# A rewritten order of steps for the middle and last batches of an attention and expert kernel

**Profile.** The page is one execution under the profiler, slowest core; times in us unless marked ns, Lnnn a source line. Parts: engine busy times, 40 slices in busy tenths (PEclk is TensorE's granted clock), DMA queues, the critical chain, the costliest instruction groups (busy, mean ns, idle before and its releaser), DMA issues.

```text
span 3196.4 us, 58506 instructions
## 1 busy us (share of the span) xinstructions
PE 3010.5 (94%) x18752; PEld 1401.2 (44%) x18752; DVE 2729.6 (85%) x8449; ACT 1816.4 (57%) x4125; POOL 1059.3 (33%) x1295
## 2 busy tenths in 40 slices
...
DMA packets 136930, 143.84 MB, mean 45 GB/s; under 512 B 29080, under 2 KB 111280, under 8 KB 136368
## 3 DMA queue, kind: packets, MB, share of 16 engines
...
## 4 chain that ended last, share of the span: by engine, by line
PE 71%; DVE 15%; issue 6%; SPq 4%; DMA 2%; ACT 1%; POOL 0%; DVEq 0%; ACTq 0%; POOLq 0%
PE bank L1071 25%; PE attend L1167 14%; PE bank L1128 9%; PE scores L1145 8%; PE bank L1108 5%; DVE bank L919 3%; PE bank L1191 3%; DVE maxima L922 3%; PE bank L1117 2%; DMA x_in<-in_x 2%; SPq L639 2%; PE bank L1175 2%; DVE picked L1024 1%; SPq L649 1%; PE bank L1182 1%
## 5 line engine op out<-in xcount | busy, mean ns | idle before, releaser
L790 ACT ACTIVATE weights<-scores 128x512 f32<-128x512 f32 (+3 forms) x3072 | 1332.8, 491 | 941.5 <-PE scores L1145 937.7
L919 DVE CUSTOM_DVE_ANT_0 bank<-bank,far_q 128x128 f32<-128x128 f32 (+3 forms) x2048 | 956.3, 516 | 120.0 <-PE bank L1128 107.6
L709 POOL TENSOR_SCALAR_AFFINE_SELECT weights<-weights 128x512 f32<-128x512 f32 x512 | 324.2, 636 | 1151.5 <-ACT weights L790 1151.5
L922 DVE TENSOR_REDUCE maxima<-bank 128x1 f32<-128x512 f32 x1024 | 645.9, 681 | 65.3 <-PE bank L1128 62.5
L1167 PE MATMUL attend<-weights,values 128*32 128x512 f32 (+3 forms) x6144 | 669.6, 521 | 0.1
L1128 PE MATMUL bank<-k_stack,q_stack 48*128 48x512 f16 (+3 forms) x3072 | 596.9, 340 | 60.0 <-DVE maxima L922 24.5
L1145 PE MATMUL scores<-q_stack,k_stack 51*128 51x512 f16 (+3 forms) x3072 | 556.0, 336 | 22.7 <-ACT weights L790 13.5
L1128 PEld LDWEIGHTS bank<-k_stack,q_stack 48*128 48x128 f16 x3072 | 179.8, 94 | 548.6 <-issue 337.2
L1071 PE MATMUL bank<-wexp_hi,zT_hi 128*128 128x512 f32 x1024 | 367.3, 440 | 0.4
L1145 PEld LDWEIGHTS scores<-q_stack,k_stack 51*128 51x128 f16 x3072 | 159.7, 94 | 419.1 <-ACT weights L790 230.0
L1045 DVE SCALAR_TENSOR_TENSOR z<-bank,picked,z 128x256 f32<-128x256 f32 x512 | 247.5, 483 | 94.6 <-PE bank L1071 82.7
...
## 6 DMA issues: line engine op xcount, KB each, us to landing
parts_scratch<-parts SPq DMA_DIRECT2D x128, 256.0 KB, 2.1
q_stack<-parts_scratch SPq DMA_DIRECT2D x384, 64.0 KB, 2.3
k_stack<-parts_scratch SPq DMA_DIRECT2D x384, 64.0 KB, 2.2
...
q_stack<-lowrows SPq DMA_DIRECT2D x384, 4.0 KB, 1.7
...
```

What stands on the lines that cost most here:

```text
L709: pool.affine_select(out=block, in_=block, compare_op=ALU.is_ge, fill=no_weight, base=0, pattern=[[0, QUAD], [1, P]], channel_multiplier=- ...
L790: act.activation(weights[:, n % NW, hh, c0:CH], st[(QUAD * n + hh) % NS][:, c0:CH], ACT.Exp, scale=DH ** -0.5).then_inc(S["weights_ready"], 1)
L919: dve.tensor_tensor_reduce(out=b[:, 0:w], in0=b[:, 0:w], in1=far_q[:, CH - w:CH], scale=1.0, scalar=-SENTINEL, op0=ALU.add, op1=ALU.max, a ...
L922: dve.tensor_reduce(dst, b[:, 0:w], AX.X, ALU.max).then_inc(fr, 1)
```

**Old kernel.**

| | before |
|---|---|
| median of three runs | 3225.46 us |
| profiled execution: time, span | 3198.11 us, 3196.4 us |
| TensorE busy | 3010.5 us (94%) |
| VectorE busy | 2729.6 us (85%) |
| ScalarE, GpSimd busy | 1816.4 us (57%), 1059.3 us (33%) |
| mean granted TensorE clock | 0.961 of full speed |

**Computes.**

```python
# x: (16, 1024, 256); 16 heads of 16; 8 experts, the best 2 weighted
def attn(x):
    q, k, v = split(x @ W_qkv)                 # heads, then rope on q and k
    att = einsum('bhtd,bhsd->bhts', q, k) / sqrt(16) + causal_mask
    y = einsum('bhts,bhsd->bhtd', softmax(att), v)
    return y.reshape(B, T, 256) @ W_o
def ffn(x):
    gate = softmax(x @ Wg + bg)                # top 2 of 8, renormalised
    y = einsum('bsi,eoi->bseo', x, We) + be
    return einsum('bseo,bse->bso', y, gate_sparse)
x = layernorm(x + attn(x))
x = layernorm(x + ffn(x))
```

**Change tried.** Both tables are rewritten. Every step of the old tables is in the new ones. Beside that, an expert step's VectorE part now waits for the bias step of its own pair of tiles (`t // 2`) where it waited for the second one. Of MIDDLE, rows 0 to 14 are shown, and some of the later ones; LAST has the same order without the next batch's steps.

```diff
 MIDDLE = steps("""
-XL.0 B.0.0.0 B.0.0.1
-ST.0.0 ST.0.1 PV.46 B.0.0.2 B.0.0.3 ST.0.2 ST.0.3 XL.1 B.0.1.0 B.0.1.1 PV.47 YE.3.1 B.0.1.2 B.0.1.3 XT.0 B.0.2.0
-  B.0.2.1
-ST.1.0 ST.1.1 XR.1 YT.3.1 B.0.2.2 B.0.2.3 VCOPY.3 MC.3 ST.1.2 ST.1.3 XT.1 XR.0 LOAD.0 MASK.0
-ST.2.0 ST.2.1 B.0.3.0 B.0.3.1 PV.0 ST.2.2 ST.2.3 B.0.3.2 B.0.3.3 XL.2 MASK.2 QK.0.0 MASK.1
-ST.3.0 ST.3.1 B.0.4.0 B.0.4.1 XT.2 ST.3.2 ST.3.3 B.0.4.2 B.0.4.3 MASK.3 PV.1 XL.3
-ST.4.0 ST.4.1 B.0.5.0 B.0.5.1 XT.3 ST.4.2 ST.4.3 B.0.5.2 B.0.5.3 PV.2 B.0.6.0 B.0.6.1 HT.0.1 HT.0.0 ROPE.0.0
-  PV.3 YE.0.0 MT.3
-ST.5.0 ST.5.1 B.1.0.0 B.1.0.1 WO.0.0 ST.5.2 ST.5.3 B.0.6.2 B.0.6.3 CAST.0.0 WO.0.1 HT.1.0 QK.0.1 B.0.7.0 B.0.7.1
-ST.6.0 ST.6.1 R1.0 HT.1.1 B.0.7.2 B.0.7.3 ROPE.0.1 ST.6.2 ST.6.3 PV.4 B.0.8.0 B.0.8.1 B.1.0.2 B.1.0.3
...
-ST.12.0 ST.12.1 MASK.11 B.1.2.2 B.1.2.3 PV.10 PV.11 ST.12.2 ST.12.3 QK.0.2 GA.0
-ST.13.0 ST.13.1 MASK.12 QK.0.3 ROPE.0.2 YE.0.1 ST.13.2 ST.13.3 MASK.13 GB.0 B.1.3.0 B.1.3.1 WO.1.1
-ST.14.0 ST.14.1 GT.0 ST.14.2 ST.14.3 MASK.14 B.1.3.2 B.1.3.3 PV.12
...
-ST.22.0 ST.22.1 B.2.0.2 B.2.0.3 MOE.0.2.1 B.2.1.0 B.2.1.1 ST.22.2 ST.22.3 MOE.0.2.2
-ST.23.0 ST.23.1 B.2.1.2 B.2.1.3 MOE.0.2.3 B.1.10.2 B.1.10.3 MASK.22 ST.23.2 ST.23.3 PV.21 LOAD.2
...
+XL.0
+ST.0.0 ST.0.1 B.0.0.0 B.0.0.1 PV.46 XL.1 PV.47 B.0.0.2 B.0.0.3 YE.3.1 ST.0.2 ST.0.3 B.0.1.0 B.0.1.1 B.0.1.2
+  B.0.1.3
+ST.1.0 ST.1.1 XT.0 B.0.2.0 B.0.2.1 ST.1.2 ST.1.3 XR.1 YT.3.1 XT.1 MC.3
+ST.2.0 ST.2.1 XL.2 B.0.2.2 B.0.2.3 MASK.0 PV.0 XR.0 MASK.1 B.0.3.0 B.0.3.1 ST.2.2 ST.2.3 PV.1
+ST.3.0 ST.3.1 B.0.3.2 B.0.3.3 QK.0.0 XT.2 B.0.4.0 B.0.4.1 MASK.2 ST.3.2 ST.3.3 VCOPY.3 PV.2 B.0.4.2 B.0.4.3 XL.3
+ST.4.0 ST.4.1 XT.3 MASK.3 QK.0.1 LOAD.0 ROPE.0.0 HT.0.1 MT.3 HT.0.0 ST.4.2 ST.4.3 B.0.5.0 B.0.5.1 PV.3 B.0.5.2
+  B.0.5.3
+ST.5.0 ST.5.1 ROPE.0.1 WO.0.0 B.1.0.0 B.1.0.1 YE.0.0 ST.5.2 ST.5.3 WO.0.1 HT.1.0 R1.0 HT.1.1
+ST.6.0 ST.6.1 B.1.0.2 B.1.0.3 PV.4 CAST.0.0 B.1.1.0 B.1.1.1 ST.6.2 ST.6.3 B.0.6.0 B.0.6.1 PV.5 CAST.0.1
+ST.7.0 ST.7.1 B.1.1.2 B.1.1.3 N1A.0 WO.1.0 QK.0.2 B.0.6.2 B.0.6.3 ROPE.0.2 ST.7.2 ST.7.3 YT.0.0 ZT.0.0 ZT.0.1
+  QK.0.3
+ST.8.0 ST.8.1 B.1.2.0 B.1.2.1 PV.6 ST.8.2 ST.8.3 CAST.0.2 B.0.7.0 B.0.7.1 GL.0 ROPE.0.3
+ST.9.0 ST.9.1 B.0.7.2 B.0.7.3 PV.7 B.1.2.2 B.1.2.3 ST.9.2 ST.9.3 GLT.0 GA.0 GB.0 QK.1.0
+ST.10.0 ST.10.1 B.0.8.0 B.0.8.1 MASK.8 WO.1.1 ST.10.2 ST.10.3 PV.8 MASK.9
+ST.11.0 ST.11.1 B.0.8.2 B.0.8.3 PV.9 ST.11.2 ST.11.3 B.0.9.0 B.0.9.1 GT.0 MASK.10 MASK.11
...
+ST.22.0 ST.22.1 MASK.20 YT.1.0 B.2.2.0 B.2.2.1 ST.22.2 ST.22.3 PV.20 MASK.21
+ST.23.0 ST.23.1 CAST.1.1 B.1.8.0 B.1.8.1 MASK.22 PV.21 B.2.2.2 B.2.2.3 ST.23.2 ST.23.3 B.2.3.0 B.2.3.1
...
                 elif kind == "MOE":
                     g, t, ch = a
                     filled(dve, c, step)
-                    emptied(dve, c, ("BE", g, 1) if ch == 0 else ("MOE", g, t, ch - 1))
+                    emptied(dve, c, ("BE", g, t // 2) if ch == 0 else ("MOE", g, t, ch - 1))
```

More of the change, by code:

```diff
@@ L183 @@
-ST.10.0 ST.10.1 PV.8 B.1.1.2 B.1.1.3 ST.10.2 ST.10.3 GLT.0
-ST.11.0 ST.11.1 B.1.2.0 B.1.2.1 B.0.11.2 B.0.11.3 MASK.10 ST.11.2 ST.11.3 PV.9
-ST.12.0 ST.12.1 MASK.11 B.1.2.2 B.1.2.3 PV.10 PV.11 ST.12.2 ST.12.3 QK.0.2 GA.0
-ST.13.0 ST.13.1 MASK.12 QK.0.3 ROPE.0.2 YE.0.1 ST.13.2 ST.13.3 MASK.13 GB.0 B.1.3.0 B.1.3.1 WO.1.1
-ST.14.0 ST.14.1 GT.0 ST.14.2 ST.14.3 MASK.14 B.1.3.2 B.1.3.3 PV.12
-ST.15.0 ST.15.1 PV.13 ST.15.2 ST.15.3 MASK.15 BE.0.1 BE.0.0 ROPE.0.3 YT.0.1 MOE.0.0.0 MOE.0.0.1
-ST.16.0 ST.16.1 B.1.4.0 B.1.4.1 PV.14 PV.15 R1.1 ST.16.2 ST.16.3 B.1.4.2 B.1.4.3 MOE.0.0.2 B.1.5.0 B.1.5.1
-  YE.1.0
@@ L191 @@
[L191 to L196, removed]
@@ new lines @@
+ST.7.0 ST.7.1 B.1.1.2 B.1.1.3 N1A.0 WO.1.0 QK.0.2 B.0.6.2 B.0.6.3 ROPE.0.2 ST.7.2 ST.7.3 YT.0.0 ZT.0.0 ZT.0.1
[4 more added lines that the diff above has]
+ST.11.0 ST.11.1 B.0.8.2 B.0.8.3 PV.9 ST.11.2 ST.11.3 B.0.9.0 B.0.9.1 GT.0 MASK.10 MASK.11
+ST.12.0 ST.12.1 B.1.3.0 B.1.3.1 PV.10 PV.11 ST.12.2 ST.12.3 CAST.0.3 B.0.9.2 B.0.9.3 LOAD.1 ROPE.1.0 BE.0.0
+  BE.0.1
@@ new lines @@
+ST.13.0 ST.13.1 YE.0.1 MOE.0.0.0 ST.13.2 ST.13.3 B.1.3.2 B.1.3.3 QK.1.1
+ST.14.0 ST.14.1 B.1.4.0 B.1.4.1 YT.0.1 MOE.0.0.1 MASK.12 ST.14.2 ST.14.3 B.0.10.0 B.0.10.1 PV.12 MASK.13
+ST.15.0 ST.15.1 B.0.10.2 B.0.10.3 PV.13 ST.15.2 ST.15.3 B.0.11.0 B.0.11.1 MOE.0.0.2 MASK.15 B.0.11.2 B.0.11.3
+  MASK.14
+ST.16.0 ST.16.1 MOE.0.0.3 MC.0 ST.16.2 ST.16.3 B.1.4.2 B.1.4.3 PV.14 PV.15
+ST.17.0 ST.17.1 MT.0 MOE.0.1.0 B.1.5.0 B.1.5.1 ST.17.2 ST.17.3 YE.1.0 MOE.0.1.1 B.2.0.0 B.2.0.1
+ST.18.0 ST.18.1 MOE.0.1.2 ST.18.2 ST.18.3 B.2.0.2 B.2.0.3 PV.16 B.2.1.0 B.2.1.1 R1.1
@@ new lines @@
+ST.19.0 ST.19.1 B.2.1.2 B.2.1.3 PV.17 ST.19.2 ST.19.3 ROPE.1.1 B.1.5.2 B.1.5.3 MOE.0.1.3 B.1.6.0 B.1.6.1
+ST.20.0 ST.20.1 PV.18 CAST.1.0 B.1.6.2 B.1.6.3 ST.20.2 ST.20.3 MOE.0.2.0
+ST.21.0 ST.21.1 B.1.7.0 B.1.7.1 PV.19 ST.21.2 ST.21.3 B.1.7.2 B.1.7.3 MOE.0.2.1
+ST.22.0 ST.22.1 MASK.20 YT.1.0 B.2.2.0 B.2.2.1 ST.22.2 ST.22.3 PV.20 MASK.21
+ST.23.0 ST.23.1 CAST.1.1 B.1.8.0 B.1.8.1 MASK.22 PV.21 B.2.2.2 B.2.2.3 ST.23.2 ST.23.3 B.2.3.0 B.2.3.1
+ST.24.0 ST.24.1 MOE.0.2.2 ST.24.2 ST.24.3 MASK.23 B.2.3.2 B.2.3.3 PV.22 MASK.24 PV.23
@@ new lines @@
+ST.25.0 ST.25.1 B.2.4.0 B.2.4.1 MOE.0.2.3 B.1.8.2 B.1.8.3 YE.1.1 ST.25.2 ST.25.3 PV.24 B.1.9.0 B.1.9.1
+ST.26.0 ST.26.1 YT.1.1 B.1.9.2 B.1.9.3 ST.26.2 ST.26.3 N1A.1 MASK.26 MOE.0.3.0 B.1.10.0 B.1.10.1 MASK.25
+ST.27.0 ST.27.1 MOE.0.3.1 B.1.10.2 B.1.10.3 ST.27.2 ST.27.3 PV.25 PV.26 MASK.27 LOAD.2
+ST.28.0 ST.28.1 B.1.11.0 B.1.11.1 PV.27 B.1.11.2 B.1.11.3 ST.28.2 ST.28.3 MC.1 MOE.0.3.2 B.2.4.2 B.2.4.3 YE.2.0
+ST.29.0 ST.29.1 MOE.0.3.3 MT.1 ST.29.2 ST.29.3 ZT.1.1 ZT.1.0 QK.1.2 B.2.5.0 B.2.5.1
+ST.30.0 ST.30.1 YT.2.0 GL.1 B.3.0.0 B.3.0.1 ST.30.2 ST.30.3 ROPE.1.2 PV.28 B.3.0.2 B.3.0.3
@@ new lines @@
+ST.31.0 ST.31.1 B.2.5.2 B.2.5.3 B.3.1.0 B.3.1.1 ST.31.2 ST.31.3 PV.29 B.3.1.2 B.3.1.3
+ST.32.0 ST.32.1 GLT.1 GA.1 QK.1.3 ST.32.2 ST.32.3 GB.1 MASK.32 B.3.2.0 B.3.2.1 PV.30
+ST.33.0 ST.33.1 B.3.2.2 B.3.2.3 PV.31 ST.33.2 ST.33.3 B.2.6.0 B.2.6.1 PV.32 B.2.6.2 B.2.6.3
+ST.34.0 ST.34.1 MASK.33 GT.1 ST.34.2 ST.34.3 B.2.7.0 B.2.7.1 PV.33 BE.1.1 BE.1.0 MOE.1.0.0
+ST.35.0 ST.35.1 B.2.7.2 B.2.7.3 MOE.1.0.1 MOE.1.0.2 B.3.3.0 B.3.3.1 MASK.34 ST.35.2 ST.35.3 MASK.35 MOE.1.0.3
+  ROPE.1.3 MOE.1.1.0
+ST.36.0 ST.36.1 B.2.8.0 B.2.8.1 MOE.1.1.1 ST.36.2 ST.36.3 B.2.8.2 B.2.8.3 PV.34
@@ new lines @@
+ST.37.0 ST.37.1 B.2.9.0 B.2.9.1 PV.35 YE.2.1 B.3.3.2 B.3.3.3 N2.0 ST.37.2 ST.37.3 MASK.37 MOE.1.1.2 MOE.1.1.3
+  VP.0 MASK.36 CAST.1.2
+ST.38.0 ST.38.1 B.3.4.0 B.3.4.1 PV.36 B.3.4.2 B.3.4.3 ST.38.2 ST.38.3 PV.37 B.2.9.2 B.2.9.3
+ST.39.0 ST.39.1 R2.0 YT.2.1 MOE.1.2.0 MASK.38 B.2.10.0 B.2.10.1 ST.39.2 ST.39.3 MOE.1.2.1 B.2.10.2 B.2.10.3
+ST.40.0 ST.40.1 PV.38 MASK.39 PV.39 ST.40.2 ST.40.3 B.3.5.0 B.3.5.1 MOE.1.2.2 CAST.1.3
+ST.41.0 ST.41.1 YE.3.0 B.3.5.2 B.3.5.3 MOE.1.2.3 ST.41.2 ST.41.3 B.2.11.0 B.2.11.1 PV.40
@@ new lines @@
+ST.42.0 ST.42.1 B.3.6.0 B.3.6.1 N2A.0 MOE.1.3.0 ST.42.2 ST.42.3 B.3.6.2 B.3.6.3 MOE.1.3.1 B.3.7.0 B.3.7.1
+  MOE.1.3.2
+ST.43.0 ST.43.1 B.2.11.2 B.2.11.3 PV.41 B.3.7.2 B.3.7.3 ST.43.2 ST.43.3 MC.2 MOE.1.3.3
+ST.44.0 ST.44.1 LOAD.3 B.3.8.0 B.3.8.1 VP.1 N2.1 B.3.8.2 B.3.8.3 ST.44.2 ST.44.3 PV.42 B.3.9.0 B.3.9.1
+ST.45.0 ST.45.1 R2.1 MT.2 VP.2 ST.45.2 ST.45.3 MASK.45 N2A.1 B.3.9.2 B.3.9.3 PV.43 B.3.10.0 B.3.10.1 MASK.44
+ST.46.0 ST.46.1 YT.3.0 VP.3 B.3.10.2 B.3.10.3 ST.46.2 ST.46.3 PV.44 B.3.11.0 B.3.11.1 MASK.46
@@ L227 @@
+ST.47.0 ST.47.1 B.3.11.2 B.3.11.3 ST.47.2 ST.47.3 MASK.47 PV.45
 """)
 LAST = steps("""
[L230 to L255, removed]
@@ L256 @@
-ST.23.0 ST.23.1 MOE.0.2.3 B.1.10.2 B.1.10.3 MASK.22 ST.23.2 ST.23.3 PV.21
-ST.24.0 ST.24.1 MASK.23 PV.22 PV.23 B.1.11.0 B.1.11.1 ST.24.2 ST.24.3 MOE.0.3.0 B.1.11.2 B.1.11.3
-ST.25.0 ST.25.1 MOE.0.3.1 MOE.0.3.2 YE.1.1 ST.25.2 ST.25.3 MOE.0.3.3 MASK.24
-ST.26.0 ST.26.1 MC.1 MASK.25 ST.26.2 ST.26.3 PV.24 MASK.26
-ST.27.0 ST.27.1 ZT.1.0 ZT.1.1 ST.27.2 ST.27.3 MT.1 PV.25
-ST.28.0 ST.28.1 GL.1 MASK.27 ST.28.2 ST.28.3 YT.1.1 PV.26
-ST.29.0 ST.29.1 PV.27 YE.2.0 GLT.1 ST.29.2 ST.29.3 GA.1
-ST.30.0 ST.30.1 GB.1 PV.28 ST.30.2 ST.30.3 PV.29
@@ L264 @@
-ST.31.0 ST.31.1 PV.30 ST.31.2 ST.31.3 GT.1
-ST.32.0 ST.32.1 PV.31 ST.32.2 ST.32.3 BE.1.0 BE.1.1 YT.2.0 MOE.1.0.0
-ST.33.0 ST.33.1 MASK.32 MOE.1.0.1 ST.33.2 ST.33.3 MOE.1.0.2
-ST.34.0 ST.34.1 MOE.1.0.3 MASK.33 ST.34.2 ST.34.3 MASK.34 PV.32 PV.33
-ST.35.0 ST.35.1 MOE.1.1.0 ST.35.2 ST.35.3 PV.34
-ST.36.0 ST.36.1 MASK.35 MOE.1.1.1 ST.36.2 ST.36.3 MOE.1.1.2 PV.35
-ST.37.0 ST.37.1 MASK.36 YE.2.1 MOE.1.1.3 ST.37.2 ST.37.3 PV.36
-ST.38.0 ST.38.1 N2.0 ST.38.2 ST.38.3 MOE.1.2.0 MASK.37
-ST.39.0 ST.39.1 MASK.38 R2.0 MOE.1.2.1 ST.39.2 ST.39.3 PV.37 MASK.39 PV.38
@@ L273 @@
-ST.40.0 ST.40.1 MOE.1.2.2 ST.40.2 ST.40.3 MOE.1.2.3
-ST.41.0 ST.41.1 MOE.1.3.0 PV.39 ST.41.2 ST.41.3 YT.2.1 MOE.1.3.1 N2A.0
-ST.42.0 ST.42.1 MOE.1.3.2 MOE.1.3.3 YE.3.0 ST.42.2 ST.42.3 PV.40
-ST.43.0 ST.43.1 PV.41 N2.1 ST.43.2 ST.43.3
-ST.44.0 ST.44.1 R2.1 ST.44.2 ST.44.3 PV.42
-ST.45.0 ST.45.1 PV.43 MASK.44 ST.45.2 ST.45.3 N2A.1 PV.44
-ST.46.0 ST.46.1 MASK.45 ST.46.2 ST.46.3 YT.3.0
```

(14 more changed lines are left out.)

30 lines of the change are left out of this document (added).

**Predicted.** TensorE was taken to bound the kernel, busy 3010.5 of 3196.4 us. Loads 27, gates 20 and switching 20 us made 67; less 17 taken back, 50 us, from 3225 to 3175 us, range 3125 to 3222.

**Outcome.** The edit saved 3.5% of the run time.

The new kernel took 3101.48 us (median of four runs, 3094.61 to 3113.54) where the old one, beside it, took 3216.78; the ratio is 0.9649, 95% interval 0.9596 to 0.9702. That is 115 us, where 50 were forecast.

The account below looks back on a forecast made before the run.

Parts of the forecast that it names:

- the packed QK steps: QK.0.0 to QK.0.3 in rows 3 to 7: ScalarE waits to refill rope buffers; with more VectorE meetings, 17 us taken back.
- switching: TensorE's visits away from score tiling: near 0.19 us each, about 100 to 93 a middle batch, 20 us over 15 batches.
- the input loads: XL.2 and XL.3 ahead of LOAD.0 in SyncE's queue: of TensorE's 38.5 us wait about 27 go, 10.9 at the start stays.
- the gates' transpose: GT.0 more than a full row of steps behind GB.0: about 20 us of TensorE's 21.9 us wait goes.

**Why the prediction was too small.**

The direction was right and the size was not: 3175 us was forecast in a range of 3125 to 3222, and 3101.48 was measured. Two causes of the 115 us were each shown by a kernel with that move alone, and a third by what is left and by TensorE's busy time.

**The largest was not in the sum: VectorE's gate steps no longer run beside GpSimd's ropes.** In the old order the two gate computations of a batch stood just behind a rope step in the table, and a gate product of 32 columns on VectorE took 1.29 us, the length of the rope product on GpSimd that it started beside; with the two ropes moved behind the gates and nothing else changed it took 0.19 us, VectorE was busy 5.2 us less in a batch, and the old kernel went from 3204.37 to 3158.97 us, 45 us. With two ropes put back in front of the gates of the new order, and one mask step moved a row forward, the kernel took 3245.61 us, a loss of 150 us by the ratios to the old kernel, part of it through TensorE's clock, whose mean fell from 0.962 to 0.935. The prediction put this term at nothing: it looked at VectorE only as an engine that TensorE would now meet more often, and took 17 us back for that and for the packed QK steps. It should have asked why VectorE lagged: the mean of 1159 ns for 32 columns, beside 180 to 190 ns for like steps, stood in the trace before. The Trainium skill, "SBUF — State Buffer", section "Who interferes with whom", says that a VectorE instruction with two SBUF inputs, or one in a mode that uses two ports, and a GpSimd instruction that reads SBUF block each other outright; the trace agrees, with 1.29 us against 0.19. No run here shows which mode the casts ran in, which read one tensor and were held too.

**The second was there but mis-sized: switching.** Score products use 48 or 51 rows of TensorE's array, most other products all 128. The prediction took 0.19 us for a visit away from the score products, 7 visits fewer, 1.3 us a batch. TensorE's busy time in a middle batch at full clock fell by 2.9 us, from 180.71 to 177.78. The price left out the score pair ahead of a visit. The old kernel's timeline:

```profile
1500.84 0.39 PE L1128 MATMUL bank<-k_stack,q_stack 48*128 48x512 f16 x2
1501.07 0.38 PE L1145 MATMUL scores<-q_stack,k_stack 51*128 51x512 f16 x2
1501.38 0.66 PE L1175 MATMUL bank<-ident,head_out 128*128 128x128 f32 x4
```

A pair before another pair holds TensorE 0.23 us, a pair before a transpose 0.31: 0.08 us more, which with the 0.19 makes 0.27 us. And the count went over all visits, 100 to 93; those to the full array alone fell by eleven, from 63 to 52. Eleven times 0.27 is 3.0 us, an estimate: it leaves out that four more visits to the 32-column tiling now start from scores. With eleven visits to the full array split in two again in the new order, by score products put between, TensorE was busy 3.9 us longer in a batch and the kernel took 3171.46 us, by the ratios 77 us more, some of it new waits. With eleven visits joined in the old order the busy time did not fall (181.60 us), beside many new waits for ScalarE, and the kernel took 3281.13 us; so the price of a switch rests on the timeline and on the splits, and the run with the joins leaves it open how much of the 2.9 us is switching. The Trainium skill, "TensorEngine Tiling (Array Packing)", section "Key Properties", says that a change of the tiling mode drains TensorE; the trace agrees, at about 0.27 us for the way there and back. Over the old order with only the loads and ropes moved (ratio 0.9772), the full change (0.9649) is 1.2% or 40 us better. Batches at full clock account for some 31 us of it: 14 times 2.2 us, 2.9 us less busy and 0.7 us more idle. The rest is not traced.

**The third was right: the input loads.** Some 27 us were forecast from putting two loads ahead of twelve other transfers in SyncE's queue. Done alone in the old order this won 24 us (3179.96 against 3204.37), and the wait fell from 38.5 to 16.9 us, not to the 10.9 given to the start.

**One term was wrong: the gates' transpose.** Its wait of 21.9 us was to vanish with more steps between the gates and it. It is 23.1 us still: 7.2 us in two waits for the gates, and a new 15.9 us, in 15 waits, for VectorE, which is behind with maxima there, to empty the bank that the transpose needs. Distance was the wrong cause too: with only the two ropes moved and the transpose where it was in the old order, the wait fell to 7.2 us. What had made the gates late was mostly the slow VectorE steps.

**The fear was empty: the packed QK steps.** Four projections of the next batch now stand close together, and ScalarE was feared to wait there for the rope buffers. The new order's waits show no more for ScalarE's weights than before (10.7 us against 13.5), and those for VectorE's maxima, the one at the gates' transpose included, are 46.0 us against 47.5; so the 17 us taken back were not spent.

By the ratios, loads and ropes moved together in the old order gave 73 of the 115 us, and about 40 are left for the rest of the new order. The rewritten last table has little part in it: from the end of the fourteenth middle batch to its own end the profiled kernel took 265.0 us before and 263.1 after.

TensorE's clock has a share in these gains. Of the fourteen middle batches of the profile three have a mean granted clock that rounds to 1.00 before and eight after; over all fourteen TensorE was busy 183.0 us a batch before and 178.8 after, 4.2 us less where batches at full clock show 2.9. The 1.3 us between, 18 us in fourteen batches, are an estimate of what fewer stretches at half clock gave back.
